# Second attention: several steps put one quarter later, and the value products split over two batches

### Which function is being tuned?

```python
q = (Q @ wQ_w.T + wQ_b).reshape(N, -1, H, DK).transpose(0, 2, 1, 3)
k = (K @ wK_w.T + wK_b).reshape(N, -1, H, DK).transpose(0, 2, 1, 3)
v = (V @ wV_w.T + wV_b).reshape(N, -1, H, DV).transpose(0, 2, 1, 3)
scores = jnp.einsum('bhqd,bhkd->bhqk', q, k) * scale
scores = jnp.where(attnMask[:, None, :, :], jnp.float32(-10000.0), scores)
attns = jax.nn.softmax(scores, axis=-1)
out = jnp.einsum('bhqk,bhkd->bhqd', attns, v)
out = out.transpose(0, 2, 1, 3).reshape(N, -1, DV * H)
return out @ wOut_w.T + wOut_b
...
logits = jnp.einsum('td,ed->te', xt, Wr)
k_scores, k_ids = jax.lax.top_k(jax.nn.softmax(logits, axis=-1), K)
```

### What does the change do?

Inversion, transposition and the copy of the transposed product follow one quarter later than before; the mix is issued in odd quarters instead of even ones, the copy of its result before the exponentials of the next quarter; the projection and the residual move with them. The two halves of a batch's value product, both issued in the batch before, are now issued in the last quarter of the batch before and the first of its own. Every step of the routing starts two quarters later, some of its steps are shifted against the others, and the scatters of group 2 are issued two per quarter. What was the loop's last transposition and projection is now issued behind the loop.

```diff
@@ -1657,7 +1657,7 @@
         def routing(s):
 
 
-            return [(k, s - slot(n1 + 1, 0)) for k, (n0, n1) in enumerate(route.GROUPS) if n1 < NB]
+            return [(k, s - slot(n1 + 1, 2)) for k, (n0, n1) in enumerate(route.GROUPS) if n1 < NB]
 
         with nc.Block() as block:
             @block.sync
@@ -1691,12 +1691,14 @@
                         batch.cut_columns(g, n + 1)
                     for q in range(NQ):
                         for k, at in routing(slot(n, q)):
-                            if at == 1:
+                            if at == 0:
                                 route.gpsimd_rstd(g, k)
-                            if at == 3:
+                            if at == 2:
                                 route.gpsimd_twice(g, k)
-                            if 0 <= at - 10 < route.scatters(k):
-                                route.gpsimd_scatter(g, k, at - 10)
+                            pace = 2 if k == 2 else 1
+                            if 0 <= pace * (at - 10) < route.scatters(k):
+                                for j in range(pace):
+                                    route.gpsimd_scatter(g, k, pace * (at - 10) + j)
                         if 4 <= slot(n, q) < 8:
                             route.gpsimd_constants(g, slot(n, q) - 4)
                         probabilities(n, q)
@@ -1763,15 +1765,17 @@
                         route.tensor_turn(t, v_ps[:], k)
 
                 def route_step(k, n, at):
-                    if at in (5, 9):
+                    if at == 5:
                         t.wait_ge(x_done, n - 1)
+                        route.tensor_logits(t, y_ps, k)
+
+                def route_rank(k, n, at):
+                    if at == 10:
+                        t.wait_ge(x_done, n - 2)
+                        route.tensor_rank(t, y_ps, k)
+
+                def route_read(k, at):
                     if at == 5:
-                        route.tensor_logits(t, y_ps, k)
-                    if at == 9:
-                        route.tensor_rank(t, y_ps, k)
-
-                def route_read(k, at):
-                    if at == 6:
                         t.wait_ge(route.xnT_done, k + 1)
                     if at == 7:
                         t.wait_ge(route.away_done, k + 1)
@@ -1785,29 +1789,35 @@
                     for q in range(NQ):
                         if q % 2 == 1 and slot(n, q) + 1 < SLOTS:
                             scores((slot(n, q) + 1) // 2)
-                        if q >= 2 and n + 1 < NB:
+                        for k, at in routing(slot(n, q)):
+                            route_rank(k, n, at)
+                        if q == 3 and n + 1 < NB:
                             for k, at in routing(slot(n, q)):
-                                if at == 6:
+                                if at == 5:
                                     route_read(k, at)
-                            values(n + 1, q - 2)
-                        if slot(n, q) >= 2:
-                            turn(*from_slot(slot(n, q) - 2))
+                            values(n + 1, 0)
+                        if q == 0 and n:
+                            values(n, 1)
+                        if slot(n, q) >= 3:
+                            turn(*from_slot(slot(n, q) - 3))
                         for k, at in routing(slot(n, q)):
                             route_turn(k, n, at)
-                        if q % 2 == 0 and n:
+                        if q % 2 == 1 and n:
                             mix(n - 1, q // 2)
-                        if q == 3 and n:
+                        if q == 1 and n >= 2:
                             for k, at in routing(slot(n, q)):
                                 if at in (7, 11):
                                     route_read(k, at)
-                            project(n - 1)
+                            project(n - 2)
                         for k, at in routing(slot(n, q)):
                             route_step(k, n, at)
-                        if slot(n, q) == SLOTS - 4:
+                        if slot(n, q) == SLOTS - 3:
                             t.wait_ge(valued, 2 * NB)
                             route.tensor_count(t, v_ps, 0)
                         if slot(n, q) == SLOTS - 2:
                             route.tensor_spots(t, v_ps, 0)
+                turn(NB - 1, 1)
+                project(NB - 2)
                 turn(NB - 1, 2)
                 mix(NB - 1, 0)
                 route.tensor_table(t, v_ps, 0)
@@ -1848,15 +1858,19 @@
                 for n in range(NB):
                     for q in range(NQ):
                         s = slot(n, q)
+                        if q == 2 and n:
+                            copy_out(n - 1, 0)
+                        if q == 0 and n >= 2:
+                            copy_out(n - 2, 1)
                         if s >= 1:
                             exponentials(*from_slot(s - 1))
-                        if s >= 2:
-                            copy_turned(*from_slot(s - 2))
-                        if q % 2 == 0 and n:
-                            copy_out(n - 1, q // 2)
+                        if s >= 3:
+                            copy_turned(*from_slot(s - 3))
                         for k, at in routing(s):
                             route_step(k, at)
+                copy_out(NB - 2, 1)
                 exponentials(NB - 1, 3)
+                copy_turned(NB - 1, 1)
                 copy_turned(NB - 1, 2)
                 copy_out(NB - 1, 0)
                 copy_turned(NB - 1, 3)
@@ -1921,11 +1935,13 @@
                 for n in range(NB):
                     for q in range(NQ):
                         maximum(n, q)
-                        if slot(n, q) >= 1:
-                            invert(*from_slot(slot(n, q) - 1))
-                        if q >= 2 and n + 1 < NB:
-                            copy_values(n + 1, q - 2)
-                        if q == 0 and n >= 2:
+                        if slot(n, q) >= 2:
+                            invert(*from_slot(slot(n, q) - 2))
+                        if q == 3 and n + 1 < NB:
+                            copy_values(n + 1, 0)
+                        if q == 0 and n:
+                            copy_values(n, 1)
+                        if q == 2 and n >= 2:
                             residual(n - 2)
                         for k, at in routing(slot(n, q)):
                             route_step(k, at)
@@ -1937,6 +1953,7 @@
                             route.vector_valid(v, v_ps, 0)
                         if slot(n, q) == SLOTS - 1:
                             route.vector_hot(v, v_ps, 0)
+                invert(NB - 1, 2)
                 invert(NB - 1, 3)
                 v.wait_ge(x_done, NB - 2)
                 residual(NB - 2)
```

More of the change, by code:

```diff
@@ L1765, in route_step @@
                 def route_step(k, n, at):
-                    if at in (5, 9):
+                    if at == 5:
                         t.wait_ge(x_done, n - 1)
-                    if at == 5:
                         route.tensor_logits(t, y_ps, k)
-                    if at == 9:
+                def route_rank(k, n, at):
+                    if at == 10:
+                        t.wait_ge(x_done, n - 2)
                         route.tensor_rank(t, y_ps, k)
                 def route_read(k, at):
-                    if at == 6:
+                    if at == 5:
                         t.wait_ge(route.xnT_done, k + 1)
```

### Where does the old version spend its time?

How to read it: one execution, slowest core, us unless ns; L and a number is a source line. 1 busy time by engine, 2 the same in 40 slices (tenths; PEclk the granted TensorE clock), 3 DMA queues, 4 the chain that set the end, 5 groups by cost and what they waited for, 6 DMA issues and landing times. The chain is left out here.

```text
span 805.8 us, 16102 instructions
## 1 busy us (share of the span) xinstructions
PE 655.0 (81%) x5159; PEld 499.9 (62%) x5159; DVE 556.2 (69%) x1129; ACT 505.4 (63%) x1146; POOL 328.2 (41%) x308
## 2 busy tenths in 40 slices
PE   4367665658999999996899788978888597899990
PEld 2245444437878878885677577857777464566660
DVE  7689898996587888777874777877979434233332
ACT  3677777736788878884454688877777542344440
POOL 4546555584023332200430454466484413433232
PEclk9757788856999999999899899999999989899995
DMA  4695443411499996200300021121220010211105
GB/s 124 147 225 134 77 104 75 90 15 53 117 164 182 169 185 119 62 22 26 117 0 1 9 85 49 49 63 57 58 62 13 23 35 30 57 42 40 39 22 156
DMA packets 121735, 62.43 MB, mean 77 GB/s; under 512 B 66099, under 2 KB 110006, under 8 KB 121537
## 3 DMA queue, kind: packets, MB, share of 16 engines
q1 hardware_dynamic: 98112, 46.37, 24.4%
q10 hardware_dynamic: 21280, 10.95, 9.3%
q0 software_dynamic: 2272, 4.24, 1.6%
HBM read 41.11 MB, written 19.83 MB: 76 GB/s over the span
## 5 line engine op out<-in xcount | busy, mean ns | idle before, releaser
L1020 DVE TENSOR_TENSOR b_in_lo<-b_inner,b_in_hi 128x512 fp32r<-128x512 f32 x128 | 99.2, 809 | 40.4 <-ACT b_in_hi L956 40.3
L968 ACT ACTIVATE b_inner<-b_up,b_b_now 128x512 f32<-128x512 f32 x128 | 87.5, 687 | 32.0 <-PE b_up L721 30.6
L1826 ACT ACTIVATE f_expd<-f_s,f_negmax 128x128 f32<-128x128 f32 x256 | 90.9, 379 | 11.7 <-DVE f_negmax L1886 11.6
L600 POOL TENSOR_TENSOR a_prob<-a_expd,a_rtotal 128x1024 f32<-128x1024 f32 x32 | 75.7, 2364 | 54.3 <-DVE a_rtotal L514 53.0
L1683 POOL TENSOR_TENSOR f_prob<-f_expd,f_rtotal 128x512 f32<-128x512 f32 x64 | 66.7, 1041 | 75.8 <-DVE f_rtotal L1894 73.2
L956 ACT ACTIVATE b_in_hi<-b_inner 128x512 fp32r<-128x512 f32 x128 | 79.8, 632 | 0.0
L2182 DVE TENSOR_TENSOR d_inner<-d_relu,d_u 128x512 f32<-128x512 f32 x39 | 26.8, 687 | 71.0 <-PE d_u L2076 68.6
L2048 POOL DMA_INDIRECT expert_rows<-d_y,d_rows x39 | 38.0, 974 | 84.2 <-DVE d_y L2189 82.7
L511 DVE TENSOR_REDUCE a_total<-a_expd 128x64 f32<-128x1024 f32 x32 | 62.8, 1964 | 9.5 <-ACT a_expd L553 9.5
L712 POOL TENSOR_TENSOR b_w_hi<-b_w,b_zeros 128x512 fp32r<-128x512 f32 x14 | 21.6, 1540 | 108.8 <-PE b_down L721 57.0
L1734 PE MATMUL f_t<-ident,f_prob 128*128 128x128 f32 x256 | 42.4, 290 | 23.5 <-POOL f_prob L1683 22.7
(11 more groups left out here) (276 smaller groups left out, 1715.4 us busy)
## 6 DMA issues: line engine op xcount, KB each, us to landing
routed_rows<-b_empty ACTq DMA_DIRECT2D x1, 8385.0 KB, 88.3
b_gate_rows<-gate_rows SPq DMA_DIRECT2D x8, 1024.0 KB, 14.6
kn<-k_parts SPq DMA_DIRECT2D x16, 288.0 KB
qn<-q_parts SPq DMA_DIRECT2D x16, 288.0 KB
b_w<-in_W_dram SPq DMA_DIRECT2D x14, 256.0 KB, 15.9
d_rows<-routed_rows SPq DMA_DIRECT2D x39, 65.0 KB, 1.8
qk<-in_Wg_dram SPq DMA_DIRECT2D x8, 256.0 KB, 2.8
qk<-in_Wu_dram SPq DMA_DIRECT2D x8, 256.0 KB, 3.1
```

The source lines that it names most:

```text
L600: g.tensor_tensor(prob[:, b, :, half * HT:half * HT + HT], expd[:, b, half, :, :], rtotal[:, half, :].unsqueeze(1).broadcast_to([P, H, HT] ...
L968: a.activation(inner[:, k % 2, c, :], up_ps[:, c, :], ACT.Gelu, bias=b1_now[:, b, c:c + 1]).then_inc(innered, 1)
L1020: v.tensor_tensor(in_lo[:, k % 2, c, :], inner[:, k % 2, c, :], in_hi[:, k % 2, c, :].bitcast(F32), ALU.subtract).then_inc(in_lo_done, 1)
L1826: ins = a.activation(expd[:, q, j, :], s_ps[:, q, j, :], ACT.Exp, bias=negmax[:, q, j:j + 1], accum_out=total[:, q, j:j + 1])
```

### How fast was the old version?

| | |
|---|---|
| time, median of 3 | 805.93 us |
| the profiled execution's own time | 807.56 us |
| its span in the profile | 805.8 us |
| PE busy (TensorE matmul) | 655.0 us, 81% |
| PEld busy (weight load, overlaps PE) | 499.9 us, 62% |
| DVE busy (VectorE) | 556.2 us, 69% |
| ACT busy (ScalarE) | 505.4 us, 63% |
| POOL busy (GpSimd) | 328.2 us, 41% |

### What did the forecast say?

The prediction took TensorE's in-order list as the limit, in a loop of waits with VectorE and GpSimd where routing runs. Of 19.6 us waits 11 saved, about 1 us drain added, net 10: 805.9 to 796 us, range 786 to 805.

### What happened to the run time?

The edit cost 1.8% of the run time.

The changed kernel takes 822.04 us (median of 4, 821.64 to 823.02), the kernel before 806.63 us beside it: ratio 1.0184, 95% interval 1.0151 to 1.0216. It is slower by 15 us where 10 us less was forecast.

The account below looks back on a forecast made before the run.

Parts of the forecast that it names:

- ScalarE copies the mix in the slot after it, where it waited 17.2 us in all: Second attention, ScalarE: copying the mix's result one slot after the mix gives slack to a copy that waited 17.2 us.
- Four buffers for scores and exponentials allow this: Second attention: four buffers for scores and exponentials were said to permit one more quarter of slack per link; no separate size.
- the mechanism on the other links: Routing stretches: a quarter more slack, so the inverse needn't wait for exponentials just issued (31.1 us), nor transposes for GpSimd's product (19.6).
- 11 were counted on: TensorE's wait before the transposes for GpSimd's product: 11 of 19.6 us to be saved, the rest kept by VectorE's limit.
- Little is to be had: Second attention without routing: TensorE is already busy 18.95 of 20 us, so little gain was expected there.
- The drain: Behind the second attention's loop: one copy of 0.6 us and one transposition after the last exponentials, about 1 us added.
- The strongest other way that was named: Routing stretches: product buffers held a quarter longer and routing steps hold TensorE again, about 809 us; chance of slower 0.12.

### Why was the prediction wrong?

The forecast was 796 us, a gain of 10 us; measured were 822.04 us, a loss of 15.

**The main cause** is the place of ScalarE's two copies of the mix's result ahead of the exponentials. Each waits there for TensorE, the first for the projection of the batch before (2.47 us), the second for the mix (0.44 us), and the exponentials wait behind it. TensorE's next score products need these exponentials and waited 1.70 and 0.76 us a batch for them, 29.6 us in all. So score products, mix, projection, copy, exponentials and the next score products followed one another in one chain. A batch without routing took 12.50 us in place of 10.77, and the ten batches with routing 12.8 on average in place of 12.4. With only these two copies put back behind the exponentials the kernel took 803.88 us, ratio 0.9949 (0.9926 to 0.9973) to the kernel before, and a batch 9.92 us. With only the first put back, or with a second buffer for what it writes and the order kept, it took 807.70 and 807.65 us, and a batch 10.74 us in both.

**The step that failed first**: "ScalarE copies the mix in the slot after it, where it waited 17.2 us in all". A quarter of slack was counted for every step that moved. For the copy this holds only of its wait for the mix, and even that wait fell only from 17.2 to 10.2 us. The copy also waits for the projection, since each half of the result has one buffer. Before, the projection was issued ahead of the mix that the copy needs anyway, and the copy came last in ScalarE's slot. The change issues the projection behind that mix, at the end of the slot just before the copy, and the copy ahead of the exponentials. TensorE had one transposition of 0.60 us between that projection and the score products, against 0.5 us of copy and 1.4 us of exponentials on ScalarE. The diff and the kernel before showed all of this: the order of the two calls, the wait in the copy and the new place of the projection.

**"Four buffers for scores and exponentials allow this"** was too loose for the same reason. Score products come in pairs of quarters, and each pair reuses the buffers of the pair before the last one as soon as its exponentials have read them. So exponentials that come late hold the scores, which head all other work.

**Right in kind was** the mechanism on the other links: in the changed kernel VectorE waited 6.9 us for exponentials before it could invert, where it was 31.1, and TensorE 4.6 us in front of the transposes for GpSimd's product, where it was 19.6. But part of this came of TensorE being held up elsewhere. With the two copies put back, TensorE waited 13.9 us for the product: 8.5 in the loop, where it was 17.1, and 5.4 behind it, where it was 2.5. That is 5.7 us less in all, where 11 were counted on. The loop, from the first to the last score product, took 170.5 us against 184.4 before the change. That its gain of 13.9 us lies near the 11 is partly luck: 3.7 us of it are work that moved behind the last score product. And in the execution profiled before the change two transpositions and two mixes in the routing part of the loop ran at a lower clock: 1.12 and 1.11 us where 0.66 is usual, 1.98 both where 1.09 is, by an estimate from these durations 2.7 us more. With the copies put back none did.

**Where the gain lies was wrong.** "Little is to be had" where no routing runs rested on one window in which TensorE was busy 18.95 of 20 us. The timeline had a wait of 1.05 us for the product in a batch of 10.77. With the copies put back that wait was gone and a batch took 0.85 us less; where routing runs a batch gained 0.5 of 12.4 us.

**The drain was mis-sized**: 1 us was counted, for one copy and one transposition. From the last score product to the start of the last projection it took 19.7 us, 6.0 more than before. Behind the last scores now stand a projection, a mix and a transposition more, 1.95 + 1.09 + 0.66 = 3.7 us of TensorE. Its waits in the drain add up to 5.3 us where they were 3.9. And one transposition and one mix behind the longest of them took 1.3 us longer than the same work elsewhere. These three make 6.4 us by the trace. The first of them is no loss by itself, as the loop is shorter by the same work; the waits and the slower work are. With the two causes of the longest wait taken away, on top of the two copies put back, the drain shrank by 2.4 us but the loop grew by 3.1, and the time did not fall (ratio 0.9968, 0.9950 to 0.9986); how much of the drain is unavoidable wasn't settled. The drain is most of what keeps the kernel with the copies put back from the forecast: its loop gained 13.9 us, its drain gave back 7.6, and it took 803.88 us, 4 us less than the kernel before, where 10 had been forecast.

**The strongest other way that was named**, two product buffers held longer and routing steps that hold TensorE again, is not what happened: from 450 to 620 us TensorE waited 0.7 us for the product, where it was 17.1, and not at all for a routing step, where it was 3.5. It waited 31.6 us for exponentials. Nor is the loss tied to the routing: of the 6.8 us by which the loop grew 3.5 came before the first group was routed.

### What carries over to other kernels?

When a step is moved in a software pipeline, write down every condition it waits for, the release of the buffer it writes too, and ask what stands behind it on its own engine. A step that may wait belongs behind the work that feeds the busiest engine, or needs another buffer. Deferring work by a quarter also moves it behind the last of the loop: count the projections, mixes and transpositions that then run with little beside them, and subtract the same work from the loop.

### What was not expected of the hardware?

After its 2.22 us wait in the drain TensorE ran the next work at a lower granted clock. TensorE's timeline of the changed kernel:

```profile
640.07 1.04 PE L1736 MATMUL f_t<-ident,f_prob 128*128 128x128 f32 x4 [2.22 <-POOL f_prob L1683]
641.03 1.98 PE L1748 MATMUL f_o<-f_probT,f_val 128*64 128x128 f32 x16
```

The window from 639 to 642 us of the same kernel, with its length, the busy us of TensorE's matmuls, its weight loads, VectorE, ScalarE and GpSimd, the granted clock, the DMA share and GB/s:

```profile
639.00:642.00 3.00, 1.94 (x14) 1.61 (x16) 2.17 (x9) 2.66 (x12) 2.54 (x3) 0.70 0.07 22
```

A mean granted clock of 0.70 is part full speed (2.4 GHz) and part the lower level (1.2 GHz): the transposition took 1.04 us where 0.66 was usual, the mix 1.98 where 1.09 was. Most waits of 1.70 us in the loop had no such price: the clock was 1.00 in every window of 20 us from 460 to 620 us. The last of them, in front of the score products at 625.14 us, had:

```profile
625.00:630.00 5.00, 4.86 (x39) 4.05 (x39) 4.31 (x16) 2.57 (x11) 1.04 (x1) 0.66 0.00 0
```

The transposition behind it took 1.05 us and the mix 1.83. And with the count product one slot earlier, TensorE waited 2.17 us at the same place in the drain, and the transposition behind it took 0.63 us, the mix 1.09. So the length of the one wait does not tell whether the clock falls; what does stays open.
